# MLP chunks with the second matmul held back at their begin, a ring of six gated tiles, and the sums read out in two halves

**Profile.** One profiled execution on the slowest core, in us unless ns is written; L12 is line 12 of the kernel. 1 busy time (PEld: TensorE's weight loads), 2 busy tenths in 40 slices (PEclk: granted clock), 3 DMA queues, 4 the chain that ended last, 5 costly groups with the idle time before them and its releaser, 6 DMA issues. The chain is left out here.

```text
span 4239.7 us, 69277 instructions; the slowest of 8 cores (4180.3 to 4239.7 us)
## 1 busy us (share of the span) xinstructions
PE 3445.3 (81%) x24040; PEld 2128.4 (50%) x24040; DVE 1887.8 (45%) x4023; ACT 1397.1 (33%) x2674; POOL 464.5 (11%) x456
## 2 busy tenths in 40 slices
PE   2767674558999589898898996999949898988889
PEld 1323231224444266666666663444426666666666
DVE  4999985445555233233323323555522333323332
ACT  3555542226677311111111112676711111111111
POOL 1222111000000101000000001000111010101110
PEclk9889887779999789999999998999969999999999
DMA  6111005983544702111101014353560101111110
GB/s 131 44 39 45 21 16 140 292 250 68 119 116 104 168 26 57 49 43 34 50 26 51 26 36 93 84 128 90 121 160 36 70 36 70 43 64 57 49 70 21
DMA packets 132341, 333.11 MB, mean 79 GB/s; under 512 B 18386, under 2 KB 51538, under 8 KB 132004
## 3 DMA queue, kind: packets, MB, share of 16 engines
q1 hardware_dynamic: 89316, 253.19, 17.8%
q0 software_dynamic: 42688, 75.50, 11.0%
HBM read 286.69 MB, written 109.05 MB: 93 GB/s over the span
## 5 line engine op out<-in xcount | busy, mean ns | idle before, releaser
L1118 PE MATMUL psM_ag_m<-hT_m,w 128*128 128x256 bf16 x10752 | 1335.1, 279 | 216.9 <-DVE fsc_m L1225 205.9
L1118 PEld LDWEIGHTS psM_ag_m<-hT_m,w 128*128 128x128 bf16 x10752 | 1066.0, 100 | 508.9 <-issue 264.3
L1093 ACT ACTIVATE glx_m<-psM_ag_m,b1g_m 128x256 f32<-128x256 f32 x704 | 334.9, 476 | 1797.3 <-PE psM_ag_m L1118 1757.0
L1225 DVE SCALAR_TENSOR_TENSOR fsc_m<-psM_ag_m,b1a_m,glx_m 128x256 bf16<-128x256 f32 x704 | 339.4, 482 | 1187.4 <-ACT glx_m L1093 1162.3
L1133 PE MATMUL psM_acc_m<-w,fsc_m 128*128 128x512 bf16 (+1 forms) x2816 | 745.7, 385 | 7.1 <-DVE xu_m L1203 7.1
L763 ACT ACTIVATE at<-psA_sim,bnd 128x512 bf16<-128x512 f32 (+1 forms) x608 | 373.8, 682 | 44.5 <-PE psA_sim L815 44.3
L1133 PEld LDWEIGHTS psM_acc_m<-w,fsc_m 128*128 128x128 bf16 (+1 forms) x2816 | 276.7, 99 | 219.6 <-issue 47.5
L862 PE MATMUL psA_p<-hT,wq 128*128 128x512 bf16 x1024 | 261.8, 402 | 9.5 <-ACT rsd L785 7.4
L809 PE MATMUL psA_sim<-qw,kw 64*128 64x512 bf16 x960 | 234.1, 303 | 0.0
L314 PE MATMUL psk<-Bk,wk 128*128 128x512 bf16 x512 | 133.9, 409 | 89.7 <-DVE Bv L396 89.7
L508 PE MATMUL psB_mm<-wob,yb 128*128 128x512 bf16 x512 | 128.8, 419 | 94.4 <-DVE X L525 63.1
(11 more groups left out here) (156 smaller groups left out, 4024.4 us busy)
## 6 DMA issues: line engine op xcount, KB each, us to landing
xr<-sc_xf SPq DMA_DIRECT2D x64, 512.0 KB, 5.3
sc_xm<-xr SPq DMA_DIRECT2D x64, 512.0 KB, 3.5
xu_m<-sc_xm SPq DMA_DIRECT2D x32, 1024.0 KB, 7.5
w<-w1l POOLq DMA_DIRECT2D x32, 672.0 KB, 10.7
x<-x SPq DMA_DIRECT2D x32, 512.0 KB, 3.9
X<-x SPq DMA_DIRECT2D x8, 2048.0 KB, 20.5
sc_x<-X SPq DMA_DIRECT2D x32, 512.0 KB, 15.4
sc_xf<-XF SPq DMA_DIRECT2D x32, 512.0 KB, 14.0
```

Source lines behind the costliest of these rows:

```text
L1093: e.activation(glx[n % 2][0:wj, :], g, AF.Gelu, bias=b1g[lo:lo + wj, j:j + 1]).then_inc(a_g, 1)
L1118: mm = e.matmul(out[:, 256 * part:256 * (part + 1)], w1[:, g, col:col + 128], h[:, g, :], start=(part == 0 and g == 0), stop=(part == 1 an ...
L1225: e.scalar_tensor_tensor(fsc[n % 3][0:wj, :], ps_ag[n % 2][0:wj, 0:256], b1a[0:wj, j:j + 1], glx[n % 2][0:wj, :], ALU.add, ALU.mult).then_ ...
```

**Old kernel.**

- time, median of 3 runs: 4373.1 us (4253.47 to 4568.6)
- profiled execution: time, span of the slowest core: 4241.26 us, 4239.7 us
- spans of the 8 cores: 4180.3 to 4239.7 us
- PE busy: 3445.3 us (81%)
- DVE busy: 1887.8 us (45%)
- ACT busy: 1397.1 us (33%)
- POOL busy: 464.5 us (11%)
- chain that ended last: PE 20% of the span, DMA 4%, DVE 2%
- granted clock in the two MLP stretches (1490 to 2540 us, 2950 to 4235 us): 0.95, 0.93

**Task.**

```python
h = shift_token(x)                       # second half of the columns comes from the row before
h = (h - mu) / jnp.sqrt(var + 1e-05) * lg + lb
h = h @ w1 + b1                          # 1024 -> 2 * 2730
a, g = jnp.split(h, 2, axis=-1)
h = a * jax.nn.gelu(g, approximate=False)
x = x + h @ w2 + b2                      # 2730 -> 1024
```

**Patch.** At a chunk's begin `down` no longer follows two tiles behind `up`: tiles 0 and 1 are put down after `up` of tile 4, tiles 2 and 3 after tile 5, tile 4 after tile 6, and from then on it is two behind again. `fsc` has six buffers instead of three, and the gate's wait for its buffer follows. `evac` is split: banks 0 and 1 (rows 0 to 127) are read after the gate of tile 1, banks 2 and 3 after the gate of tile 2, in both cases before the `stat` of that place. Some small tiles move to other addresses.

```diff
+DOWN_OF = {0: (-2,), 1: (-1,), 2: (), 3: (), 4: (0, 1), 5: (2, 3), 6: (4,)}
...
-        fsc = [at_(nc, "fsc%d" % i + L, [128, TC2], BF16, 67 + i / 2) for i in range(3)]
-        glx = [at_(nc, "glx%d" % i + L, [128, TC2], F32, 68.5 + i) for i in range(2)]
+        fsc = [at_(nc, "fsc%d" % i + L, [128, TC2], BF16, 67 + i / 2) for i in range(6)]
+        glx = [at_(nc, "glx%d" % i + L, [128, TC2], F32, 70 + i) for i in range(2)]
...
-                    mm = e.matmul(ps_acc[b][:, :], fsc[n % 3][0:JW[j], 128 * (b // 2):128 * (b // 2 + 1)],
+                    mm = e.matmul(ps_acc[b][:, :], fsc[n % 6][0:JW[j], 128 * (b // 2):128 * (b // 2 + 1)],
...
                 up(n)
-                if n >= 2:
-                    down(n - 2)
+                for k in DOWN_OF.get(j, (j - 2,)):
+                    if NJ * c + k >= 0:
+                        down(NJ * c + k)
...
-            def evac(c):
+            def evac(c, banks):
                 e.wait_ge(p_w2, n0["p_w2"] + NJ * (c + 1))
                 e.wait_ge(g_x, n0["g_x"] + 2 * (c + 1))
-                for b in range(4):
+                for b in banks:
...
-                if n >= 3:
-                    e.wait_ge(p_w2, n0["p_w2"] + n - 2)
-                e.scalar_tensor_tensor(fsc[n % 3][0:wj, :], ps_ag[n % 2][0:wj, 0:256], b1a[0:wj, j:j + 1],
+                if n >= 6:
+                    e.wait_ge(p_w2, n0["p_w2"] + n - 5)
+                e.scalar_tensor_tensor(fsc[n % 6][0:wj, :], ps_ag[n % 2][0:wj, 0:256], b1a[0:wj, j:j + 1],
                                        glx[n % 2][0:wj, :], ALU.add, ALU.mult).then_inc(v_f, 1)
-                if j == 1 and c:
-                    evac(c - 1)
+                if j in (1, 2) and c:
+                    evac(c - 1, (2 * j - 2, 2 * j - 1))
...
-            evac(NCH2 - 1)
+            evac(NCH2 - 1, range(4))
```

More of the change, by code:

```diff
@@ L1014, in stage_mlp @@
         hT = [at_(nc, "hT%d" % p + L, [128, 8, TC2], BF16, 59 + 4 * p) for p in range(2)]
-        fsc = [at_(nc, "fsc%d" % i + L, [128, TC2], BF16, 67 + i / 2) for i in range(3)]
-        glx = [at_(nc, "glx%d" % i + L, [128, TC2], F32, 68.5 + i) for i in range(2)]
-        lg, lb, b1a, b1g = [at_(nc, n + L, [128, m], F32, 70.5 + k / 8)
+        fsc = [at_(nc, "fsc%d" % i + L, [128, TC2], BF16, 67 + i / 2) for i in range(6)]
+        glx = [at_(nc, "glx%d" % i + L, [128, TC2], F32, 70 + i) for i in range(2)]
+        lg, lb, b1a, b1g = [at_(nc, n + L, [128, m], F32, 72 + k / 8)
                             for k, (n, m) in enumerate((("lg", 8), ("lb", 8), ("b1a", NJ), ("b1g", NJ)))]
[L1019 to L1022, removed]
+        bst = [at_(nc, "bst%d" % i + L, [128, 2, 6], F32, 72.5 + i / 8) for i in range(2)]
+        mv = at_(nc, "mv" + L, [128, 2, 2], F32, 72.75)
+        vh, xh, nb, rs = [at_(nc, n + L, [128, 2], F32, 72.875 + k / 8) for k, n in enumerate(("vh", "xh", "nb", "rs"))]
+        shf = at_(nc, "shf" + L, [128, 2], I32, 73.375)
         wq = K.wq
```

**Effect.** The kernel now needs 1.2% more time.

The changed kernel takes 4294.01 us (median of 6 runs, 4277.26 to 4708.2); the kernel before, in 6 runs, 4313.28 us (4232.78 to 4652.41). The ratio is 1.0124 (95% interval 1.0076 to 1.0171): slower by 1.2%. The medians lie the other way round because some runs of each kernel were disturbed, the cores of one die at a lower granted clock; the ratio leaves those out. The profiled executions take 4241.26 us before and 4285.77 us after.

What follows compares the result with a forecast made beforehand. TensorE was taken to bound the MLP, waiting in a loop at each chunk's begin that the change lengthens; 1.2 + 0.9 = 2.1 us in 28 chunks gave 59 us on 4373.1, so 4432 us, range 4295 to 4465.

Steps and rivals of the forecast that it cites:

- The readout ends later, so the reload starts later: At a chunk's begin, the readout's second half waits for tile 2's gate; write, load, `stat` come 1.5 us later, perhaps 1.0.
- W2 work moves from before the wait to behind it: Before TensorE's wait only tiles 0 and 1 are down, not 0 to 2; 0.9 us of work moves behind it.
- The removed bank waits are worth nothing: Waits for the banks, met by an early `down`, are 7.1 us in all; removing them does nothing for the reload.
- The slow stretch behind the wait stays: After TensorE's wait at a chunk's begin, the slow stretch, where `up` took 3.57 us, stays.
- The case in which the clock no longer fell: Strongest way to no loss: behind the wait, 2.5 us back per chunk against 2.1 lost, time 4362 us.
- The sum: Per chunk 1.2 + 0.9 = 2.1 us, in 14 chunks of each of two layers: 59 us, or 1.4%.
- The base: Time of the kernel before, 4373.1 us, to which the loss of 59 us was added.
- The lower bound: Low end of the range, 4295 us, given as the lowest run of before with the same loss.

**Why the mechanism was forecast rightly and the time was not.**

The main cause of the measured outcome (ratio 1.0124, interval 1.0076 to 1.0171) is a loop through memory at every chunk's begin, which the change lengthens by 1.1 us, and behind which it puts 0.86 us of W2 work that used to be done ahead of the wait. VectorE reads the sums out into `xu`; `xu` is written; the next input is loaded into the same buffer; and VectorE, whose queue is in order, stands in front of the statistics of that input before it may gate tile 3, for which TensorE then waits. With the statistics taken six tiles later, so that nothing stands in front of the load, the kernel before took 3973.86 us and the changed one 3954.4 us, ratios 0.937 and 0.933: the loss of 1.2% is there only while the loop is.

- **The readout ends later, so the reload starts later: right.** The forecast was 1.5 us, or 1.0 where the second write had been queued behind the first, and the sum took 1.2. The readout ends 1.59 us later. The load is issued 7.12 us after the readout's begin instead of 5.83, 1.29 us later, since the second write now lands 2.90 us after its issue instead of 3.20. The statistics begin 1.10 us later (14.41 against 13.31), since they follow the load's issue by 0.19 us less. With the readout split and the order of W2 as before, the kernel was slower by 0.60% (0.34 to 0.87%), and its load was issued 1.24 us later.
- **W2 work moves from before the wait to behind it: right in the traces, small in the time.** The forecast was 0.9 us; a tile's `down` takes 0.86 us from start to start. With the order of W2 alone changed, and the readout in one piece, TensorE waited 215.4 us on the gate instead of 194.7, but the kernel was only 0.19% slower, with no difference inside the interval (-0.10 to 0.49%). In its trace the work was paid for (0.99 us more from the gap's end to the next readout), but the next input was there 0.64 us sooner, by a write that landed 0.27 us sooner and a load that took 0.37 us less. Why they were faster was not found. So the times alone do not show this part's share; the traces do.
- **The removed bank waits are worth nothing: right, though they were twice the 7.1 us shown.** They went from 7.1 us to 0.0, and by the starts of the matmuls they had cost 0.52 us a chunk. But TensorE came to the same gate of tile 3 with or without them: its gap ends 1.09 us later and begins 1.40 us sooner, 0.86 us by the moved work and 0.52 us by these waits, and so they became a part of the gap. When the split alone raised them to 54.5 us, the wait on the gate fell from 194.7 to 174.2 us. Only with the statistics late does removing them show, in a period of 57.72 us against 58.25.
- **The slow stretch behind the wait stays: nearly.** The granted clock was 0.50 in the 4.7 us after the wait that was read before, which is the 1.2 GHz level, after 6.8 us with no matmul. The Trainium skill's page "TensorE: Matmul & The Clock Gate" says in its Part 1, "The HAM clock gate", that an idle array is put to half rate; this trace agrees, with that 0.50. But the longer wait did not lengthen the stretch: the half-rate time in the 10 us behind it fell from 4.45 to 3.94 us a chunk, and half of the 0.51 us, 0.25 us, came back. The case in which the clock no longer fell, and the loss with it, did not come.
- **The sum: near, and somewhat too large.** Forecast, 2.1 us a chunk, 59 us, 1.4%. Measured, 1.10 + 0.86 - 0.25 = 1.71 us in the 28 chunks with a reload, and 1.57 us by the period of all 30; 30 x 1.57 = 47 us, and the ratio of 1.0124 is 53 us of 4241.26.
- **The base: wrong, and this is the step that failed.** The sum was put on the median of the three runs of before, 4373.1 us, and gave 4432 with a lower bound of 4295; the changed kernel took 4294.01 us, 138 us under the forecast and 1 us under the bound. Two of those three runs (4373.1 and 4568.6) stood well above the third and the profiled execution (4253.47 and 4241.26). The base was 132 us above the execution from which every duration in the sum had been read, and the sum itself 6 to 12 us too large. The same 59 us on the profiled execution would have given 4300; six runs of before have a median of 4313.28. The lower bound was said to be the lowest run with the same loss, but that is 4253.47 + 59 = 4312 us, and the forecast gives no working for 4295. So it is luck that the bound came within 1 us.

The largest number of this case was in the profile before and was not used in the forecast: the wait on the gate (194.7 us a core) and the half-rate stretches behind it (28 x 4.45 / 2 = 62 us) are 257 us, and taking the statistics late gave 6.3% (5.9 to 6.7%). The page "DMA: Bandwidth & Descriptors" of the Trainium skill has among its "Rules for kernel authors": issue the DMA early, compute, and wait on its semaphore late. The runs agree, with 3973.86 us against 4241.26. The page gives as the gain that the fixed setup cost overlaps; here the gain is that the gate no longer stands behind the wait.

**What to carry to other kernels.**

In an engine's in-order queue, an instruction that waits for a DMA holds up everything behind it, also work that needs nothing of it; put it where the DMA has long landed, here six tiles later, before reordering anything around the wait. When an order is changed at such a place, ask two things: does it bring the loop's first step (here the last bank read, which frees the buffer) sooner or later, and does it leave the waiting engine more or less to do meanwhile? Work that fills a wait is free, and work moved behind one is paid in full, as the bank waits and the moved `down` were here. And put a forecast difference on the level of the execution from which its durations were read.

**What the runs showed of the hardware.**

- TensorE's waits cost it more than their own length: after gaps of 7.30 us on the mean it ran 4.45 us at half rate. After gaps of 9.80 us it was 3.94 us, after 6.58 us 4.04 us, and after 8.04 us 4.74 us; so the cost does not grow with the gap in this span of gaps. With gaps of 0.60 us or less there was none.
- The same load took on the mean between 7.11 and 7.48 us from issue to the first use in the four kernels in which VectorE stood waiting for it. What sets these 0.4 us was not tried.
- The write of the second half of `xu` landed 3.20 us after its issue in the kernel before and 2.90 us after it with the split readout, where the two writes are further apart. But with the order of W2 alone changed it was 2.93 us, with the writes no further apart than before; so the distance is not shown to be the cause.
- TensorE's short waits cost it more than the idle time shown: 0.24 us a chunk were shown where the starts came 0.52 us later.
